# A decoder layer with routed experts: half the residual carried in the gathered rows, 11 gather and 6 output buffers

## What was changed

A row in DRAM becomes 520 words: 264 as before and 256 of half the residual, (x + t)/2, for which the bias sum is halved by one more GpSimd operation for each group and the scales are halved. A gather brings the whole row. Weighing a tile adds its half residual in the first of its two operations, so z0 + z1 is the output. The load of `resid` and its four sums are gone. The gathers go to 11 buffers, one each in `cst`, `p2`, `pn2` and `pT2` and seven in `v2`, and tiles are weighed into 6 buffers. A scatter waits for the one three before it. The last group's z1 load, sum and output go in two halves. The last group's half residuals are formed 8 and 5 steps earlier in VectorE's loop, and tile 17's gather waits for their store.

```diff
+GOT, YS = 11, 6
-    rows = nc.dram_tensor("rows", [B * L, ROW // 2], U32, kind="Internal").ap()
+    rows = nc.dram_tensor("rows", [B * L, RW + D], U32, kind="Internal").ap()
-    base = nc.dram_tensor("resid", [B * L, D], F32, kind="Internal").ap()
...
-        got = [room.cells(RW, U32) for _ in range(SLOTS)]
+        homes = [Room(cst)] + [Room(t[:].rearrange("p a b c -> p (a b c)")) for t in (p2, pn2, pT2)]
+        homes += [Room(v2[:].rearrange("p b n -> p (b n)"))] * (GOT - len(homes))
+        got = [room.cells(RW + D, U32) for room in homes]
...
-        ys = [room.cells(D) for _ in range(SLOTS)]
-        resid = v2[:].rearrange("p b n -> p (b n)").rearrange("p (b d) -> p b d", b=B)
+        ys = [room.cells(D) for _ in range(4)]
+        room = Room(wcl[:].rearrange("p h d -> p (h d)").bitcast(F32))
+        ys += [room.cells(D) for _ in range(YS - 4)]
...
             sp.wait_ge(base_out, 16 * G + 16)
-            sp.dma_start(resid.rearrange("p (g b) d -> p g b d", b=GB),
-                         base.rearrange("(g p b) d -> p g b d", b=GB, g=G)).then_inc(resid_in, 16)
...
-            sp.wait_ge(out_done, 16 * G)
+            sp.wait_ge(fin_done, G)
+            sp.dma_start(out_t[G - 1][:, HALVES[0]], z0[:, (G - 1) * GB:][:, HALVES[0]]).then_inc(out_done, 16)
+            sp.wait_ge(out_done, 16 * (G + 1))
...
                 pool.tensor_tensor(x1[:], x1[:], bcs[:].unsqueeze(1).to_broadcast([P, GB, D]), ALU.add)\
                     .then_inc(x1_bias, 1)
+                pool.wait_ge(x1_bias, 2 * g + 1)
+                pool.tensor_tensor(x1[:], x1[:], one_half[:].unsqueeze(2).to_broadcast([P, GB, D]), ALU.mult)\
+                    .then_inc(x1_bias, 1)
...
             def gather(t):
                 s = t % SLOTS
                 if t >= SLOTS:
-                    pool.wait_ge(tp_free, t - SLOTS + 1)
-                    pool.wait_ge(gated, t - SLOTS + 1)
+                    pool.wait_ge(gathered[s], 16 * (t // SLOTS))
+                if t >= GOT:
+                    pool.wait_ge(y_free, t - GOT + 2)
...
+                if t >= SLOTS:
+                    pool.wait_ge(scattered[s], 16 * (t // SLOTS))
                 pool.wait_ge(y_free, t + 2)
-                pool.indirect_dma_start(picked, bass.IndirectOffsetOnAxis(dst_row[:, t:t + 1], 0), ys[s], None,
+                pool.indirect_dma_start(picked, bass.IndirectOffsetOnAxis(dst_row[:, t:t + 1], 0), ys[t % YS], None,
...
             pool.wait_ge(row_out, 16 * (G - 1) + 16)
+            pool.wait_ge(base_out, 16 * (G - 1) + 16)
             pool.wait_ge(idx_done, 1)
             gather(0)
+            pool.wait_ge(pj_full[0], PJ * (G - 1) + PROJ + 4)
+            pool.wait_ge(pj_full[1], PJ * (G - 1) + PROJ + 4)
             gather(1)
...
                 if t == FULL:
                     pool.wait_ge(row_out, 16 * G + 16)
+                    pool.wait_ge(base_out, 16 * G + 16)
...
-            act.dma_start(z1[:, (G - 1) * GB:], picked_t[1, G - 1]).then_inc(z1_in[G - 1], 16)
-            act.wait_ge(fin_done, G)
-            act.dma_start(out_t[G - 1], z0[:, (G - 1) * GB:]).then_inc(out_done, 16)
+            for bs, landed in zip(HALVES, (z1_in[G - 1], last_z1_in)):
+                act.dma_start(z1[:, (G - 1) * GB:][:, bs], picked_t[1, G - 1][:, bs]).then_inc(landed, 16)
+            act.wait_ge(fin_done, G + 1)
+            act.dma_start(out_t[G - 1][:, HALVES[1]], z0[:, (G - 1) * GB:][:, HALVES[1]]).then_inc(out_done, 16)
...
             def weigh_out(t):
-                s = t % SLOTS
-                if t >= SLOTS:
-                    dve.wait_ge(scattered[s], 16 * (t // SLOTS))
+                if t >= YS:
+                    dve.wait_ge(scattered[t % SLOTS], 16 * ((t - YS) // SLOTS + 1))
                 dve.wait_ge(y_full, t + 1)
-                g, y = gate[t % GATES], yb[t % BANKS]
-                dve.tensor_scalar(ys[s], y[:, 0:D], g[:], None, ALU.mult).then_inc(y_part, 1)
+                g, y, z = gate[t % GATES], yb[t % BANKS], ys[t % YS]
+                dve.scalar_tensor_tensor(out=z, in0=y[:, 0:D], scalar=g[:], in1=got[t % GOT].bitcast(F32)[:, RW:RW + D],
+                                         op0=ALU.mult, op1=ALU.add).then_inc(y_part, 1)
...
                 if t == CHOOSE + 2:
                     weigh(G - 1)
+                    base_half(0)
...
                 if t == NEW_LANES + 2:
+                    base_half(1)
...
-                if t == NEW_LANES + 5:
-                    base_half(0)
...
-                if t == NEW_LANES + 7:
-                    base_half(1)
-
-            dve.wait_ge(resid_in, 16)
-            for g in range(G):
+
+            for g in range(G - 1):
                 b = slice(g * GB, (g + 1) * GB)
                 dve.wait_ge(z0_in[g], 16)
-                dve.tensor_tensor(z0[:, b], z0[:, b], resid[:, b, :], ALU.add).then_inc(summed, 1)
-            for g in range(G):
-                b = slice(g * GB, (g + 1) * GB)
-                dve.wait_ge(summed, g + 1)
                 dve.wait_ge(z1_in[g], 16)
+                dve.tensor_tensor(z0[:, b], z0[:, b], z1[:, b], ALU.add).then_inc(fin_done, 1)
+            dve.wait_ge(z0_in[G - 1], 16)
+            for bs, landed in zip(HALVES, (z1_in[G - 1], last_z1_in)):
+                dve.wait_ge(landed, 16)
+                b = slice((G - 1) * GB + bs.start, (G - 1) * GB + bs.stop)
                 dve.tensor_tensor(z0[:, b], z0[:, b], z1[:, b], ALU.add).then_inc(fin_done, 1)
...
```

More of the change, by code:

```diff
@@ L145, in decoder @@
         still = sb("still", [P, TOK], F16)
-        nhalf = sb("nhalf", [P, GB])
+        nhalf, one_half = sb("nhalf", [P, GB]), sb("one_half", [P, 1])
         room = Room(up[:, 0:E // 2].rearrange("p e m k d -> p (e m k d)").bitcast(F32))
@@ L265, in decoder @@
         c_t = ctxt
-        rows_t = rows.rearrange("(g b p) w -> g p b w", b=GB, g=G)
-        base_t = base.rearrange("(g b p) d -> g p b d", b=GB, g=G)
+        whole_rows = rows.rearrange("(g b p) w -> g p b w", b=GB, g=G)
+        rows_t = [whole_rows[g, :, :, 0:RW] for g in range(G)]
+        base_t = [whole_rows[g, :, :, RW:RW + D] for g in range(G)]
         row_out, base_out, up_hi, up_lo = (sem(n) for n in ("row_out", "base_out", "up_hi", "up_lo"))
@@ L297, in decoder @@
         placed = room.cells(2 * B * E)
-        room = Room(cst)
-        got = [room.cells(RW, U32) for _ in range(SLOTS)]
+        homes = [Room(cst)] + [Room(t[:].rearrange("p a b c -> p (a b c)")) for t in (p2, pn2, pT2)]
+        homes += [Room(v2[:].rearrange("p b n -> p (b n)"))] * (GOT - len(homes))
+        got = [room.cells(RW + D, U32) for room in homes]
         room = Room(up_f[:, E // 2:E].rearrange("p e n -> p (e n)"))
@@ L333, in decoder @@
         early_done, out_done = sem("early_done"), sem("out_done")
-        summed, fin_done, resid_in = sem("summed"), sem("fin_done"), sem("resid_in")
+        fin_done, last_z1_in = sem("fin_done"), sem("last_z1_in")
         picked_t = picked.rearrange("(k g p b) d -> k g p b d", k=2, b=GB, g=G)
@@ L398, in _ @@
                 sp.wait_ge(base_done, r + 1)
-                sp.dma_start(base_t[r], x2[:]).then_inc(base_out, 16)
+                sp.dma_start(base_t[r], x2[:].bitcast(U32)).then_inc(base_out, 16)
                 keep_part(4 * r + 1)
@@ L431, in _ @@
             sp.wait_ge(base_done, G + 1)
-            sp.dma_start(base_t[G - 1], x2[:]).then_inc(base_out, 16)
+            sp.dma_start(base_t[G - 1], x2[:].bitcast(U32)).then_inc(base_out, 16)
             sp.wait_ge(base_out, 16 * G + 16)
-            sp.dma_start(resid.rearrange("p (g b) d -> p g b d", b=GB),
-                         base.rearrange("(g p b) d -> p g b d", b=GB, g=G)).then_inc(resid_in, 16)
             sp.wait_ge(early_done, 1)
@@ L459, in _ @@
             pool.memset(euler[:], 2.718281828459045).then_inc(nhalf_set, 1)
-            pool.wait_ge(nhalf_set, 2)
+            pool.memset(one_half[:], 0.5).then_inc(nhalf_set, 1)
+            pool.wait_ge(nhalf_set, 3)
             def power(k, n, bs=slice(0, GB)):
@@ L517, in gather @@
                 if t >= SLOTS:
-                    pool.wait_ge(tp_free, t - SLOTS + 1)
-                    pool.wait_ge(gated, t - SLOTS + 1)
+                    pool.wait_ge(gathered[s], 16 * (t // SLOTS))
+                if t >= GOT:
+                    pool.wait_ge(y_free, t - GOT + 2)
                 known = B if t >= FULL else OLD
-                pool.indirect_dma_start(got[s], None, rows[0:known * L],
+                pool.indirect_dma_start(got[t % GOT], None, rows[0:known * L],
                                         bass.IndirectOffsetOnAxis(src_row[:, t:t + 1], 0),
@@ L832, in norm @@
                 dve.wait_ge(ln[k]["stats"], 2 * n + 2)
-                dve.tensor_scalar(veps[:, bs], mv[:, bs, 1], EPS, None, ALU.add).then_inc(ln[k]["var"], 1)
+                dve.tensor_scalar(veps[:, bs], mv[:, bs, 1], EPS if k < 3 else 0.25 * EPS, None, ALU.add).then_inc(ln[k]["var"], 1)
```

(27 more changed lines are left out.)

## The program it belongs to

```python
x = x + attention(layernorm(x))                       # causal, one head of 256
x = x + windowed_cross_attention(layernorm(x), ctx)   # 8 heads of 128, dilated windows of 64
t = layernorm(x)                                      # 2048 tokens
logits = silu(t @ rw1 + rb1) @ rw2 + rb2              # 8 experts
vals, idx = top_k(logits, 2)
w = softmax over the two chosen
eh = silu(t @ ew1[e] + eb1[e])                        # 256 -> 512
eo = eh @ ew2[e] + eb2[e]                             # 512 -> 256
out = x + t + sum over the two chosen of w * eo
```

## The kernel as it stood

| | |
|---|---|
| median of 3 runs | 473.0 us (472.33 to 474.54) |
| profiled execution | 473.96 us, its span 472.1 us |
| TensorE busy | 441.8 us (94%), mean granted clock 0.985 |
| VectorE busy | 343.8 us (73%) |
| ScalarE busy | 278.1 us (59%) |
| GpSimd busy | 165.1 us (35%) |
| DMA, 326 to 330 us | share 0.97, 365 GB/s |
| DMA, 410 to 430 us | share 0.27, 83 GB/s |
| TensorE busy, 410 to 430 us | 20.00 of 20 us |
| TensorE granted clock, 330 to 334 us | 0.69, TensorE busy 2.25 of 4 us |
| DMA, 466 to 469 us | share 1.00, 404 GB/s |

### Profiler output for the unedited kernel

The page is one execution under the profiler, slowest core; times in us unless marked ns, Lnnn a source line. Parts: engine busy times, 40 slices in busy tenths (PEclk is TensorE's granted clock), DMA queues, the critical chain, the costliest instruction groups (busy, mean ns, idle before and its releaser), DMA issues.

```text
span 472.1 us, 12262 instructions
## 1 busy us (share of the span) xinstructions
PE 441.8 (94%) x4204; PEld 302.6 (64%) x4204; DVE 343.8 (73%) x863; ACT 278.1 (59%) x719; POOL 165.1 (35%) x169
## 2 busy tenths in 40 slices
PE   8899999999999999999999999798899999999970
PEld 3454568765467855556876544777766787888840
DVE  5765667796866888775779688997578875555576
ACT  3565566346548626646734664573766777787740
POOL 1320233040034031023305002234456876777540
PEclk9999999999999999999999999999899999999995
DMA  7921000316310042540031612647123247222656
GB/s 265 397 83 47 1 1 3 133 41 206 103 56 0 0 133 90 176 136 2 1 106 50 203 60 76 258 149 247 47 64 117 74 150 267 75 82 83 181 206 248
DMA packets 20433, 54.51 MB, mean 115 GB/s; under 512 B 3381, under 2 KB 9790, under 8 KB 19616
## 3 DMA queue, kind: packets, MB, share of 16 engines
q1 hardware_dynamic: 16352, 43.34, 26.0%
q0 software_dynamic: 3744, 9.47, 6.9%
q10 hardware_dynamic: 288, 1.05, 0.6%
HBM read 37.00 MB, written 17.76 MB: 116 GB/s over the span
## 4 chain that ended last, share of the span: by engine, by line
PE 67%; DVE 15%; issue 5%; DMA 4%; POOL 3%; ACT 2%; DVEq 1%; SPq 1%; ACTq 0%; POOLq 0%
PE pj L1550 13%; PE pair L1550 12%; PE op L1844 8%; PE tpA L1952 3%; PE pair L1952 3%; PE pj L1816 2%; PE pj L1942 2%; DMA bias<-in_xbias 2%; PE pair L1942 2%; PE sc L1779 2%; PE op L1942 2%; PE sc L1942 2%; PE sc L1550 2%; DMA cst<-rows,src_row 2%; PE sc L1659 2%
## 5 line engine op out<-in xcount | busy, mean ns | idle before, releaser
L730 ACT ACTIVATE p<-sc,nm 128x128 f32<-128x128 f32 (+1 forms) x128 | 42.0, 342 | 35.9 <-DVE nm L1372 35.6
L1550 PE MATMUL pj<-up,up_f 128*128 128x512 f16 x240 | 58.4, 379 | 3.6 <-DVE rope L996 2.3
L1550 PE MATMUL pair<-up,up_f 128*128 128x512 f16 x240 | 58.3, 379 | 0.5 <-DVE down L1376 0.5
L521 POOL DMA_INDIRECT cst<-rows,src_row x39 | 47.7, 1224 | 27.3 <-DVE gate L1307 7.3
L532 POOL DMA_INDIRECT picked<-wch,dst_row x39 | 40.4, 1037 | 24.3 <-issue 9.2
L1550 PEld LDWEIGHTS pj<-up,up_f 128*128 128x128 f16 x240 | 22.5, 98 | 31.7 <-DVE rope L996 3.8
L1550 PEld LDWEIGHTS pair<-up,up_f 128*128 128x128 f16 x240 | 23.2, 98 | 28.3 <-DVE rope L996 1.5
L1844 PE MATMUL op<-wch,outs 128*128 128x256 f16 x240 | 40.3, 273 | 0.0
L464 POOL TENSOR_TENSOR rstd<-veps,nhalf 128x4 f32<-128x4 f32 (+1 forms) x14 | 13.2, 941 | 73.9 <-DVE veps L833 73.4
L564 ACT ACTIVATE up_f<-sc 128x512 f16<-128x512 f16 x39 | 23.2, 596 | 18.1 <-PE sc L1739 17.9
L1844 PE MATMUL op<-wcl,outs 128*128 128x256 f16 x120 | 32.7, 273 | 0.0
(11 more groups left out here) (298 smaller groups left out, 1121.2 us busy)
## 6 DMA issues: line engine op xcount, KB each, us to landing
raws<-in_staged SPq DMA_DIRECT2D x12, 512.0 KB, 5.2
split<-halved SPq DMA_DIRECT2D x12, 512.0 KB, 4.0
down<-split SPq DMA_DIRECT2D x4, 1024.0 KB, 6.2
rows<-row SPq DMA_DIRECT2D x4, 528.0 KB, 3.3
up<-in_ctx SPq DMA_DIRECT2D x4, 512.0 KB, 5.8
v<-in_w SPq DMA_DIRECT2D x2, 1024.0 KB, 10.4
resid<-outs SPq DMA_DIRECT2D x4, 512.0 KB
up<-split SPq DMA_DIRECT2D x1, 2048.0 KB, 9.5
```

The lines of the kernel that those rows point to most:

```text
L521: pool.indirect_dma_start(got[s], None, rows[0:known * L], bass.IndirectOffsetOnAxis(src_row[:, t:t + 1], 0), bounds_check=known * L - 1, ...
L730: last = act.activation((p2[:, 0], p2h)[s][:, i, :], logit(s)[:, i, :], ACT.Exp, bias=nm2[:, s, i:i + 1], scale=1.0, accum_out=sum2[:, s, ...
L1550: last = pe.matmul(out, w(c), v(c), start=(i == 0), stop=(i == len(terms) - 1))
```

## Expected

The prediction took TensorE to bound the loop, and the last scatter and the load after it to bound the end. Gains of 2.4 us (last output issue), 0.4 us (last store) and 0.4 us (gather wait) gave 473.0 - 3.2 = 469.8 us, range 467.3 to 473.0 us.

## Measured

The kernel now needs 0.52% more time.

| | before | after |
|---|---|---|
| median | 473.38 us (6 runs, 472.33 to 474.54) | 476.17 us (6 runs, 475.07 to 477.0) |
| ratio to the kernel before | | 1.0052, 95% interval 1.0035 to 1.0069 |
| profiled execution, its span | 473.96 us, 472.1 us | 476.27 us, 474.3 us |
| TensorE busy | 441.8 us | 442.2 us |
| VectorE busy | 343.8 us | 341.7 us |

The change makes the kernel slower by about half a per cent. The forecast was 3.2 us faster.

A forecast was written before the change was run, and what follows sets the result against it.

The forecast's parts named there:

- strongest case for a loss: Ahead of the loop: doubled first gathers meet weight loads, land 2 to 3 us late; 475 us; slower by over 0.5%: 0.11.
- The loop is paced by TensorE, and twice the gathered bytes stay hidden: Expert loop: TensorE sets the pace, doubled gathers cost nothing, and its only gather wait, 0.5 us, may come back.
- the forecast had put this at 0.4 us: Expert loop: the gain counted from TensorE's gather wait, 0.4 us.
- The extra GpSimd pass isn't on the path, as GpSimd is idle behind it: Each group's bias sum: the extra 128x1024 pass takes about 2.4 us and fits into 3.16 us of GpSimd idle time.
- The tail gives 2.8 us: Behind the loop: four sums go, last output issued 2.4 us sooner; a half-sized last store ends some 0.4 us sooner.
- the 0.4 us given to the free output buffer: Last tile's weighing: of its 0.96 us wait for a free output buffer, about 0.4 us is saved.
- the old landing times for the last scatter and the last load: Tail: last load issued at about 462.3 us, 3.5 us to landing, somewhat less for a half; halves land about 465.0, 465.6 us.

## Review

### Why the prediction was wrong

The change was forecast at 469.8 us, 3.2 us faster, and took 476.17 us, against 473.38 us for the kernel before (ratio 1.0052). The main cause is VectorE in two places that the forecast took for free. The extra GpSimd pass over the bias sum blocks it ahead of the expert loop: 1.8 us, and with the pass alone taken out the span fell by 2.0 us. The last group's two residual operations were moved into steps where it has no slack: 2.1 us, and with these alone taken out the span fell by 2.2 us. Against them stand only 1.0 us from the shorter tail and up to 1.0 us in the loop. The forecast had named 475 us as its strongest case for a loss, from first gathers that land late; they held nothing up, so that this number lies near the measured one by chance.

- **The loop is paced by TensorE, and twice the gathered bytes stay hidden: right.** With the wide gathers kept and the two residual operations taken out, the loop took 132.6 us, against 133.6 us in the kernel before. The kernel before had lost 1.0 us there at two tiles, where a gather ran beside the load of the residual; the forecast had put this at 0.4 us. The feared late first gathers held nothing up: the first tile's last expert matmul came 18.3 us behind the first turned tile, 18.4 us before.
- **The extra GpSimd pass isn't on the path, as GpSimd is idle behind it: wrong.** The idle time was there in the middle groups, and the forecast had read it in one of them. What the step left out is what VectorE does meanwhile. In the last group it forms one-hot codes for the routing from two operands in SBUF. Beside the extra pass, over 128x1024, two operations of 128x96 took 2.11 us and not 0.41 us, and TensorE's wait behind them grew from 0.46 to 2.11 us. The pass alone, put into the kernel before, gave the same 2.11 us and a ratio of 1.0064. The Trainium skill says of this, on the page "SBUF — State Buffer", section "SBUF: two separate sides", that a GpSimd operation that reads SBUF and a VectorE operation with two SBUF inputs share a pair of ports, that whichever starts first has it for the whole instruction and that the other "fully blocks". The trace agrees: the blocked operations end at 291.97 us, right behind the pass, which ends at 291.70 us.
- **Nothing was said of the two residual operations that move: the step that is missing.** The forecast counted what the change removes and adds, and these two are neither. At steps 13 and 15 they had cost nothing that shows: from the thirteenth to the seventeenth tile the kernel before took 11.9 us with them, and the changed kernel without them 12.0 us. At steps 5 and 10, where VectorE also does the routing of the last group, VectorE then stood idle for 1.32 and 1.44 us ahead of its next read of a tile's weights, and TensorE waited 1.0 and 0.4 us for it. With them left out of the changed kernel, it reached its eleventh tile 2.2 us sooner. Moved in the kernel before, with nothing else changed, they gave stalls of 1.32 and 1.30 us, a loop 2.1 us longer and a ratio of 1.0057.
- **The tail gives 2.8 us: mis-sized, 1.0 us measured.** The four sums did go, and the last scatter started 2.2 us behind the start of the last expert matmul instead of 2.6 us: the 0.4 us given to the free output buffer were right. Yet the last output went out only at 471.75 us, 10.9 us behind the start of the last expert matmul, as 10.9 us before. The forecast kept the old landing times for the last scatter and the last load. With the sums gone, the first output store goes out 2.5 us behind the start of the last matmul instead of 7.5 us, and the three stores fill the DMA engines just then: with the stores held back the scatter took 2.35 us to the issue of the load, otherwise 3.61 us, and the load 2.70 us, otherwise 3.77 us. The kernel before had 2.4 us for that scatter, which the forecast kept, so 1.2 us were lost there; the rest of the miss is in the loads, put at 2.7 and 3.3 us for the two halves. What was gained comes from the smaller last store: from its issue to the end 2.6 us instead of 3.5 us. Holding the stores back was no remedy (478.49 us), as 2 MB of output then leave at the very end.

The terms of the span add up: 1.8 us for the pass, 0.3 us from the start of the kernel and 2.1 us for the moved operations, less 1.0 us in the rest of the loop and 1.0 us in the tail, make 2.2 us. The 0.3 us are not the change's as far as is known: in the eight profiled kernels the last group's GpSimd sum started anywhere from 285.8 to 287.2 us, and two of them with the same start lay 0.7 us apart.

Two things stay open. Why VectorE stalls ahead of the read of a tile's weights one step behind a residual operation isn't shown; the stall comes and goes with the operation, in both kernels, but the profile names nothing that it waited for. And without the GpSimd pass the changed kernel spent 0.6 us more outside the span (2.57 us, and 2.62 us with the two operations left out as well, against 2.01 us with it); no run tells why. The kernel before spent 1.84 us there. So the changed kernel with neither cost, whose span is 1.5 us shorter than the old one's in the medians, keeps only 0.7 us of that in its median time, and its ratio of 0.9998 (0.9982 to 1.0014) shows no gain.

### What to carry to other kernels

Before an operation is put into an engine's idle time, look at what the engine that shares its ports does then, in every instance of the loop and in the unrolled last one above all; a tiny operation on the pacing chain can wait for the whole of a big one. An operation that is only moved must be priced at both places, by the slack of its engine there. When a serial tail is cut short, the transfers that it used to hold apart meet, so their old landing times no longer hold.

### What the runs showed of the hardware

- GpSimd's product of 128x1024 took 1.89 us in two groups and 2.76 us in the last, beside VectorE's two-operand operations, so each held up the other: the VectorE operation of 128x1024 that was under way at the pass's start ended at 289.94 us, 1.0 us into the pass, and from there the pass took 1.76 us.
- In the first group the same product took 3.82 us and cost nothing: from the first group's GpSimd sum to the last group's it took 235.9 us, as it did before the change.
- TensorE's granted clock between 10 and 15 us was 0.66 after the change and 1.00 before. TensorE had waited 1.7 us behind its warming matmuls, against 0.6 us before. The change isn't the cause: with the two residual operations left out and the same start it waited 1.0 us and kept 1.00. In the eight profiled kernels the clock was 0.66 there in the three that had waited 1.7 to 2.2 us, and 1.00 in the five that had waited 0.2 to 1.1 us.
- Three 512 KB stores slowed a scatter of 128 rows from 2.35 to 3.61 us, and did away with all that halving a 512 KB load could bring.
